# Spare matmuls, an earlier preparation of the first weights and other orders in the first and last rounds of a four-layer graph kernel

### What does this kernel compute?

```python
def _gat_heads(x, adj, W, a):            # layer 0, 4 heads, then again with 1 head
    Wh = jnp.einsum('bnf,hfo->bhno', x, W)
    f1 = jnp.einsum('bhno,ho->bhn', Wh, a[:, :O])
    f2 = jnp.einsum('bhno,ho->bhn', Wh, a[:, O:])
    e = f1[:, :, :, None] + f2[:, :, None, :]
    e = jnp.where(e > 0, e, LEAKY_ALPHA * e)
    e = jnp.where(adj[None, None] > 0, e, NEG_INF)
    return jnp.einsum('bhnm,bhmo->bhno', jax.nn.softmax(e, axis=-1), Wh)
...
x = _layernorm(x + _L0_gnn_ref(x, adj, ...))   # attention, elu, attention, elu, ffn, layernorm
x = _layernorm(x + _L1_gnn_ref(x, adj, ...))   # 8-head masked attention
x = _layernorm(x + _L2_gnn_ref(x, adj, ...))   # summed messages
x = _layernorm(x + _L3_gnn_ref(x, adj, ...))   # attention, output beside its input
```

### Which lines change?

Five things change. TensorE gets steps F, 42 in its HEAD string and 31 in its TAIL string; each is two products of the identity with the identity (512 columns each) into a PSUM bank that no stage reads. The attention vectors of the heads are loaded to one partition and spread to all by four products with a row of ones into PSUM, instead of by a broadcast load. The head weights come in four loads, one for each head, and their dot products run head by head, ahead of the masks. The strings HEAD and TAIL of all five engines have another order. The string ORDER of the loop and the loop's own steps are as before.

```diff
@@ -35,11 +35,11 @@
 
 
 HEAD = {
-    "pe": "AAAAAAAAAAAAXAABABBBBABBBBAAXBABXAAAAAAAASBAACBBBCBABBCCAXBCACBBACBAAAACCAAACCAAC",
-    "dve": "SSAASXASAASAAAXAASAAAAABBSBABBAABBABSAASAABBAAABBABBBAAABAACBBBBBAABABACACBCCXAACBCCBAAABABABCAAABCCCACXBB",
-    "act": "ASAAXASAAXAASAAAAAAAAAASAASBABBBSBXABAABAAABBAAAAAABAAAABAAACABBBBCBAAAXBCBCAAAABBAAACAAABCCCAACCAAAACB",
-    "pool": "SAAAXXAAAAABBBAXBAAAACBAABABBCAAAXACA",
-    "sp": "SSABXXSSXXSXXABXCAX",
+    "pe": "SFFFFFFFFFAFAFFFFFFFFFFFFFFFFAAFFFAFFAAAAAAAAFABBABBAFFFBBBFAAFBBBAFXAAAAAABAAFBBBBAABCACCCBCCBAAFXABBCBACABACACCXAAAAFCXFA",
+    "dve": "SSSAAASAASAAASAAAAAAABAABABBBABBSAAAAAAAABASABABABBBBABBCBBBABXASBACBCCAABCCCACBAXABBBABBACXAXBAABAABCCCAC",
+    "act": "ASAAAASAASASAAXAAAAAAAAXAASAXBBBABBABAABAAAAABAABAAAAAAABBABBAXBCBABCSCCAABAAAABCAAABBCCACBACCAAABAAACA",
+    "pool": "SAAAAAXAAABBABXBAAAABAAABCBCBAAAAAXCX",
+    "sp": "SSXSXSXSXXABXBAXCAX",
 }
 
 ORDER = {
@@ -51,11 +51,11 @@
 }
 
 TAIL = {
-    "pe": "BBBBADBCADBDBDCCACACDBCBBDADBAACACACAADCCAACDBBBDCBDBCDDCBCBCCDBBBCDCCDABCCCDDCDCCDCDDCCCDDCCDCCDCDDDDDDDDDD",
-    "dve": "DBBBBABADCADDDDBBDABCCCCACACACBBDBABDAADDBABADCABAACDCCDBCDDDCDBBBDBDABDDBDBCCCCCCCBDDBBDBCBBDBBCDCBCDCCDDDDDDDDDCDCCCCCCDDDDCDCCDCDCDDDDDDDDDDDDDDDDDD",
-    "act": "BBBADBBACDAACBCACDBADABBCDDAAADACABCADCCAAACAAABCBDDCBBDBCBCCBDDBCBCABDDCDCCDCBBCCDDCCDCDDCDDCCCCDDCCDDDDDDDDDD",
-    "pool": "BABACBBDDCAAAABCCBBCDBCDCDACDCDD",
-    "sp": "ABCBDCCDDD",
+    "pe": "BABBDCBACBCDDDBCBACADCBDABBACAABAADACCAACCDBCDFBBCDBCBDCDCBDCCBFDCDFBBBDFFFCCBCDCDFCFFFFCFFFDCCCDCCDDDDFCCCDFCCFFCDDFFDFDADDFFFFFDDFDFFFFDD",
+    "dve": "DCABBABDDBABDDBDBDCAACCCABACCACABBABADADABBDDCADBABCDCDCBDCDCDBBBDBDBDDDCDCBBCCCCCBDDDDBBBDCBBBDCBCBCDDCCDDDCCDDDCDCDCCACDCDDDCDCDCDCDDDDDDDDDDDDDDDDDD",
+    "act": "DBACBBABCDBAACCBADDAABDDAACAABBAABADAACCCDCACABACDBCDBBBBDCCCDBDBDCDBBCADDCCCCBBCCDCDCCDDCCDDDCCDCCDCDDDDDDDDDD",
+    "pool": "ABACBDBBCAAADABBACCBDCBDCCCDDCDD",
+    "sp": "CBDBCCDDAD",
 }
 
 
@@ -80,15 +80,16 @@
         yield from stage
 
 
-def pipeline(eng, key, groups, setup, x, a, b, c, d):
+def pipeline(eng, key, groups, setup, x, a, b, c, d, spare=None):
 
     end = groups - 1
+    fill = [{"F": spare(n, order[key].count("F"))} if spare else {} for n, order in enumerate((HEAD, TAIL))]
     take(HEAD[key], S=setup(), X=series(x(0, True), x(1), x(2), x(3)), A=series(a(0, True), a(1), a(2)),
-         B=series(b(0, True), b(1)), C=c(0, True))
+         B=series(b(0, True), b(1)), C=c(0, True), **fill[0])
     with eng.Fori(4, groups) as g:
         take(ORDER[key], X=x(g), A=a(g - 1), B=b(g - 2), C=c(g - 3), D=d(g - 4))
     take(TAIL[key], A=a(end), B=series(b(end - 1), b(end)), C=series(c(end - 2), c(end - 1), c(end)),
-         D=series(d(end - 3), d(end - 2), d(end - 1), d(end)))
+         D=series(d(end - 3), d(end - 2), d(end - 1), d(end)), **fill[1])
 
 
 class Banks:
@@ -287,6 +288,7 @@
         ht = rpair("heads", [P, H0 * C, G])
 
         eps = sb("eps", [P, 1], F32)
+        ones = sb("ones", [1, P], F32)
 
         xt1 = sb("xt1", [P, 2, C, G], F32R)
         qkv = sb("qkv", [P, 4 * C * G], F32)
@@ -304,7 +306,7 @@
 
         raw_wh = work[:, late:late + 2048].rearrange("p (h c n) -> p h c n", h=H0, c=C)
         raw_wp = work[:, late:late + 2048].rearrange("p (k c n) -> p k c n", k=4, c=C)
-        raw_a = work[:, late + 2048:late + 4096].rearrange("p (h k n) -> p h k n", h=H0, k=2)
+        row_a = work[0:1, late + 2048:late + 4096].rearrange("p (h n) -> p h n", h=H0)
         raw_wf = work[:, late + 2048:late + 3072].rearrange("p (k c n) -> p k c n", k=2, c=C)
         raw_wm = work[:, late + 3072:late + 4096].rearrange("p (k c n) -> p k c n", k=2, c=C)
         assert late + 4096 <= WORK
@@ -314,6 +316,7 @@
         junk = [pt1[:, n // 2, n % 2 * D:n % 2 * D + D] for n in range(2 * T)]
 
         psum = ctx.enter_context(nc.psum_tensor("psum", [P, 8, 512], F32))
+        raw_a = psum[:, 2:2 + H0, :].rearrange("p h (k n) -> p h k n", k=2)
 
         def ring(name, i, uses):
             return Banks(psum[:, i:i + 2, :], [sem(f"{name}_full{k}") for k in range(2)],
@@ -323,7 +326,9 @@
 
 
 
-        raw_heads, raw_att, raw_out, raw_att2 = sem("raw_heads"), sem("raw_att"), sem("raw_out"), sem("raw_att2")
+        raw_heads, raw_att = [sem(f"raw_heads_{h}") for h in range(H0)], sem("raw_att")
+        ones_set, att_spread = sem("ones_set"), sem("att_spread")
+        raw_out, raw_att2 = sem("raw_out"), sem("raw_att2")
         raw_ffn, raw_proj, raw_msg, raw_last = sem("raw_ffn"), sem("raw_proj"), sem("raw_msg"), sem("raw_last")
         adj_loaded = sem("adj_loaded")
         const_loaded = sem("const_loaded")
@@ -427,9 +432,12 @@
         def _(sp):
             def setup():
 
-                sp.dma_start(raw_wh, io["w_heads"].rearrange("h (c p) n -> p h c n", p=P)).then_inc(raw_heads, 16)
-                yield
-                sp.dma_start(raw_a, io["a_heads"].rearrange("(a h) (k n) -> a h k n", a=1, k=2).broadcast_to([P, H0, 2, D])).then_inc(raw_att, 16)
+                sp.dma_start(row_a, io["a_heads"].rearrange("(a h) n -> a h n", a=1)).then_inc(raw_att, 16)
+                w_h = io["w_heads"].rearrange("h (c p) n -> p h c n", p=P)
+                for h in range(H0):
+                    sp.dma_start(raw_wh[:, h:h + 1], w_h[:, h:h + 1]).then_inc(raw_heads[h], 16)
+                    if h == 1:
+                        yield
                 yield
                 sp.dma_start(raw_wo, io["w_out"].rearrange("(k p) n -> p k n", p=P)).then_inc(raw_out, 16)
                 sp.dma_start(raw_ao, io["a_out"].rearrange("(a k n) -> a k n", a=1, k=2).broadcast_to([P, 2, D])).then_inc(raw_att2, 16)
@@ -592,7 +600,8 @@
 
             def setup():
 
-                act.wait_ge(raw_heads, 16)
+                for loaded in raw_heads:
+                    act.wait_ge(loaded, 16)
                 sc_.activation(wh[0][:, :, :, :], raw_wh, ACT.Copy).then_inc(heads_rounded, 1)
                 yield
                 act.wait_ge(raw_out, 16)
@@ -796,15 +805,22 @@
             ch_s = Chain(dve, set_chain, 0)
             ch_s.start(0)
 
-            def dot_products(sem, pairs, slots):
+            def dot_products(sem, pairs, slots, done=0):
 
                 for n, (w, a, out) in enumerate(pairs):
                     ve.tensor_tensor_reduce(slots[n % len(slots)], w, a, 1.0, 0.0, ALU.mult, ALU.add, out).then_inc(sem, 1)
                     if n % len(slots) == len(slots) - 1:
-                        dve.wait_ge(sem, n + 1)
+                        dve.wait_ge(sem, done + n + 1)
 
             def setup():
 
+                ve.memset(ones[:, :], 1.0).then_inc(ones_set, 1)
+                dve.wait_ge(att_spread, H0)
+                for h in range(H0):
+                    dve.wait_ge(raw_heads[h], 16)
+                    dot_products(att_dots, [(raw_wh[:, h, c, :], raw_a[:, h, k, :], wa[:, c, k * H0 + h:k * H0 + h + 1])
+                                            for c in range(C) for k in range(2)], junk, 4 * h)
+                yield
                 dve.wait_ge(pool_set, 10)
                 ve.memset(same[0:NODES, 0:NODES].bitcast(F32), 1.0).then_inc(mask_set, 1)
                 ve.memset(same[NODES:P, NODES:P].bitcast(F32), 1.0).then_inc(mask_set, 1)
@@ -823,11 +839,6 @@
                 ch_s.link(ve.tensor_tensor(tmpc[:, 2:3], tmpc[:, 0:1], tmpc[:, 1:2], ALU.mult))
                 ch_s.link(ve.tensor_scalar(row_ok[:, :], tmpc[:, 2:3], 0.0, 1.0, ALU.mult, ALU.add))
                 yield
-                dve.wait_ge(raw_heads, 16)
-                dve.wait_ge(raw_att, 16)
-                dot_products(att_dots, [(raw_wh[:, h, c, :], raw_a[:, h, k, :], wa[:, c, k * H0 + h:k * H0 + h + 1])
-                                        for c in range(C) for h in range(H0) for k in range(2)], junk)
-                yield
                 dve.wait_ge(heads_rounded, 1)
                 ve.tensor_tensor(wh[1][:, :, :, :], raw_wh, wh[0][:, :, :, :].bitcast(F32),
                                  ALU.subtract).then_inc(heads_set, 1)
@@ -1131,7 +1142,25 @@
 
             def setup():
 
+                pe.wait_ge(ones_set, 1)
+                pe.wait_ge(raw_att, 16)
+                for h in range(H0):
+                    te.matmul(psum[:, 2 + h, :], ones[0:1, :], row_a[:, h, :], start=True, stop=True).then_inc(att_spread, 1)
                 yield from ()
+
+            def spare(tail, times):
+
+                if tail:
+                    RA.acquire(pe, groups, 0)
+                else:
+                    pe.wait_ge(pool_set, 10)
+                bank = RA.bank(0) if tail else RD.bank(0)
+                for n in range(times):
+                    if n:
+                        yield
+                    for k in range(2):
+                        te.matmul(bank.rearrange("p (a n) -> p a n", a=4), ident[:, :],
+                                  bc(ident[:, :].rearrange("p (a n) -> p a n", a=1), [P, 4, P]), start=True, stop=True)
 
```

(2 more changed lines are left out.)

### What does the profiler show before the change?

How to read it: one execution, slowest core, us unless ns; L and a number is a source line. 1 busy time by engine, 2 the same in 40 slices (tenths; PEclk the granted TensorE clock), 3 DMA queues, 4 the chain that set the end, 5 groups by cost and what they waited for, 6 DMA issues and landing times.

```text
span 1373.1 us, 39083 instructions
## 1 busy us (share of the span) xinstructions
PE 1243.5 (91%) x13632; PEld 1160.1 (84%) x13632; DVE 1113.6 (81%) x2780; ACT 884.6 (64%) x2695; POOL 559.4 (41%) x507
## 2 busy tenths in 40 slices
PE   1677999999999999999999999999999999999874
PEld 1566999998988999999889999989889999998863
DVE  4556788888888888889888888898888888897653
ACT  2435667666777676766776767667776766667431
POOL 3223444444444434444344444444444344443310
PEclk9979999999999999999999999999999999999965
DMA  6110111111111101010111110111111011100000
GB/s 197 54 32 20 37 36 33 32 40 35 34 42 42 42 27 42 31 42 27 42 42 42 31 38 31 42 31 38 42 42 42 27 36 36 42 27 21 21 13 15
DMA packets 58859, 53.01 MB, mean 39 GB/s; under 512 B 4592, under 2 KB 58416, under 8 KB 58704
## 3 DMA queue, kind: packets, MB, share of 16 engines
q1 hardware_dynamic: 58336, 51.92, 12.8%
q0 software_dynamic: 496, 0.73, 0.3%
HBM read 40.05 MB, written 8.39 MB: 35 GB/s over the span
## 4 chain that ended last, share of the span: by engine, by line
PE 72%; issue 11%; POOL 6%; DVE 5%; ACT 4%; DMA 1%; POOLq 0%; ACTq 0%; SPq 0%; DVEq 0%
PE psum L1128 18%; PE psum L1129 16%; PE psum L1130 16%; POOL hid_lo L553 3%; POOL att_lo L550 3%; PE psum L1285 2%; PE psum L1244 2%; PE psum L1364 2%; PE psum L1348 2%; PE psum L1155 2%; PE psum L1166 2%; PE psum L1335 1%; PE psum L1175 1%; ACT att_hi L708 1%; PE psum L1143 1%
## 5 line engine op out<-in xcount | busy, mean ns | idle before, releaser
L533 POOL TENSOR_TENSOR heads_lo<-work,heads_hi 128x512 fp32r<-128x512 f32 x128 | 168.1, 1324 | 199.4 <-ACT heads_hi L677 199.4
L886 DVE TENSOR_SCALAR work<-work 128x256 f32<-128x256 f32 x256 | 165.7, 697 | 7.8 <-ACT work L685 5.3
L1128 PE MATMUL psum<-share,w_heads_hi 128*128 128x256 f32 x512 | 158.3, 309 | 5.0 <-DVE work L946 2.8
L1128 PE MATMUL psum<-w_out_hi,heads_hi 128*128 128x258 f32 x512 | 150.9, 295 | 0.2 <-POOL heads_lo L533 0.2
L1129 PE MATMUL psum<-w_out_lo,heads_hi 128*128 128x258 f32 x512 | 145.5, 284 | 0.0
L1130 PE MATMUL psum<-share,w_heads_lo 128*128 128x256 f32 x512 | 145.4, 284 | 0.0
L1130 PE MATMUL psum<-w_out_hi,heads_lo 128*128 128x258 f32 x512 | 145.3, 284 | 0.0
L1129 PE MATMUL psum<-share,w_heads_hi 128*128 128x256 f32 x512 | 145.3, 284 | 0.0
L668 ACT ACTIVATE work<-psum 128x512 f32<-128x512 f32 x128 | 76.2, 596 | 77.0 <-PE psum L1130 76.8
L872 DVE BATCH_NORM_STATS2 work<-work 128x6 f32<-128x256 f32 x320 | 119.2, 414 | 4.7 <-POOL work L583 1.5
L683 ACT ACTIVATE work<-work,eps 128x2 f32<-128x2 f32 x160 | 46.4, 290 | 93.5 <-DVE work L877 93.5
(11 more groups left out here) (206 smaller groups left out, 4534.2 us busy)
## 6 DMA issues: line engine op xcount, KB each, us to landing
work<-x_dram SPq DMA_DIRECT2D x64, 256.0 KB, 2.7
work<-xT_dram SPq DMA_DIRECT2D x32, 256.0 KB, 2.6
x_swapped<-x_dram SPq DMA_DIRECT2D x64, 128.0 KB, 2.9
out_dram<-work SPq DMA_DIRECT2D x32, 256.0 KB, 2.2
qkv<-qkv SPq DMA_DIRECT2D x64, 64.0 KB, 2.0
work<-w_heads_dram SPq DMA_DIRECT2D x1, 1024.0 KB, 5.7
work<-a_heads_dram SPq DMA_DIRECT2D x1, 1024.0 KB, 8.5
qkv<-w_out_dram SPq DMA_DIRECT2D x1, 1024.0 KB, 14.9
```

The lines of the kernel that those rows point to most:

```text
L533: po.tensor_tensor(ht[1][:, C * h:C * h + C, :], hf[h % 2], ht[0][:, C * h:C * h + C, :].bitcast(F32), ALU.subtract).then_inc(ht_lo, 1)
L886: add[t](ve.tensor_scalar(dst[:, t, :], src[:, t, :], mv[:, t, 0:1], rs[:, t, 0:1], ALU.subtract, ALU.mult))
L1128: te.matmul(out, lhs[0], rhs[0], start=start, stop=False)
```

### How fast was the old version?

| | before |
|---|---|
| time, median of 3 runs | 1375.51 us (1375.4 to 1376.41) |
| time of the profiled execution | 1374.87 us |
| span of the profiled execution | 1373.1 us |
| TensorE matmul busy | 1243.5 us (91%) |
| VectorE busy | 1113.6 us (81%) |
| ScalarE busy | 884.6 us (64%) |
| GpSimd busy | 559.4 us (41%) |
| mean granted TensorE clock | 0.973 |

### What happened to the run time?

New time over old: 0.9895, so faster.

| | before | after |
|---|---|---|
| time, median of 4 runs each | 1375.95 us (1375.4 to 1376.41) | 1361.12 us (1360.04 to 1363.11) |
| ratio to before, 95% interval | | 0.9895 (0.9882 to 0.9907), about 14.4 us less |
| time and span of the profiled execution | 1374.87 and 1373.1 us | 1363.11 and 1361.3 us |
| TensorE matmul busy | 1243.5 us (91%) | 1268.1 us (93%) |
| mean granted TensorE clock | 0.973 | 0.990 |

The profiled execution after the change is the slowest of its four runs, so its span shows 11.8 us of the gain, not 14.4.

The account below looks back on a forecast made before the run. The prediction took chains of short waits between engines to bound the first and last rounds, the only ones the change could affect. It summed 1375.5 - 8 (head) - 5 (tail) + 1 (overruns) = 1363.5 us, predicting 1363 us, 8 in 10 between 1352 and 1373.

Parts of the forecast that it names:

- The loop is untouched, so only the first and last rounds can change: Loop of 28 rounds: TensorE busy almost throughout, so only rounds to about 160 us and from about 1280 us can change.
- The dot products of the first weights move forward about 2 us, behind four products of about 7 us: Kernel start: VectorE's first sixteen dots wait for four one-partition products (7 us), not the 1 MB broadcast; about 2 us earlier.
- A second set of sixteen dots goes behind more of stage A, 4 us: First rounds, 30.39 to 37.24 us: dots ahead of the copy of share move behind more of stage A, gaining 4 us.
- The split of the head weights into a high and a low part moves ahead, 2 us: First rounds, chain to the copy of share: the split of the head weights moves ahead, gaining another 2 us.
- The spare steps bring 2 us in the head: First rounds, clock 0.50 around 70 us: spare products keep it up and shorten PE's part of the chain, about 2 us.
- Net 8 us in the head: First rounds: gains of the moved steps and the clock, less some lost as later stages wait for weights; net 8 us.
- The tail gains 5 us from the clock, and the orders count nothing: Last rounds: full clock shrinks PE's busy time by perhaps 9 us, half on the chain, 5 us; no order gain counted.
- Overruns cost 1 us, and the other side would be spare steps in front of ready products: Head and tail: overruns cost 1 us; other side, half-clock spare steps delay ready products, about 1380 us; slower: 0.10.

### Why was the prediction right, and where its steps were not?

The forecast was 1363 us (1352 to 1373), faster; measured were 1361.12 us, 14.4 us under the kernel before, whose loop did not change (1012.78 and 1012.66 us between the same two steps).

The main cause is the spare products. They are products of the identity with itself that TensorE runs in its waits in the first and last rounds, and they keep its granted clock up there, where it fell to 0.50 before. With all of them taken out and everything else kept, the kernel took 1373.58 us, a ratio of 0.9975 to before; with them 0.9895. That is 11.0 of the 14.4 us. The steps of the last group, run alone in the same order, took 29.1 us before at a mean granted clock of 0.56 and 24.1 us after at 0.93; with the spare products taken out of the last rounds alone they took 28.3 us at 0.56. The Trainium skill, "TensorE: Matmul & The Clock Gate", Part 1, says that the default state is throttled and that activity releases it; the traces agree: the last group's 256-column products were 0.21 us apart without spare products in the last rounds and 0.12 us apart with them. They did not release it in every execution, as is told at the end.

Point by point, each step of the prediction in short:

- "The loop is untouched, so only the first and last rounds can change": right.
- "The dot products of the first weights move forward about 2 us, behind four products of about 7 us": right in size. The four took 7.16 us, and stage A's first product, which needs the dots, went from 18.24 to 15.79 us. It came from their place ahead of the masks. With the old 1 MB broadcast put back the dots began at 9.62 us and the first product at 15.71 us, so the small load and its four one-partition products brought nothing to that moment. That kernel took 1363.75 us, a ratio of 0.9915, and whether its 2.8 us over the full change are noise is open.
- "A second set of sixteen dots goes behind more of stage A, 4 us": wrong. Those dots still ran directly in front of the step that they held up, VectorE's copy of `share` into the operand of the head products, from 25.90 to 32.75 us. The copy started 4.5 us earlier (32.75 instead of 37.24 us), but with all spare steps taken out it still started 2.4 us earlier (34.82 us), as much as the first product; the other 2.1 us are TensorE's shorter steps between. So the moved dots gave nothing there.
- "The split of the head weights into a high and a low part moves ahead, 2 us": wrong. The split (2.28 us on VectorE) was not the last to end there; with it gone, VectorE waited 2.83 us for ScalarE's exponentials instead of 0.62.
- "The spare steps bring 2 us in the head": too small. Traces give 3.6 us, times 2.6 to 5.2 us. With only the head's spare steps taken out the ratio was 0.9914 instead of 0.9895; with the tail's out as well it was 0.9975, against 0.9937 with only the tail's out. Of this, 2.1 us are won by the first head product (38.44 us instead of 40.55). Further on the mechanism is argued only: from 60 to 80 us the mean granted clock was 0.69 before, and 0.74 both in the full change and with all spare steps out.
- "Net 8 us in the head": about right, for partly other reasons. Against the profiled execution before, a fixed step near 210 us came 7 to 11 us earlier in the traces with new orders and spare steps, and with the old tail put behind the new head the kernel took 1366.5 us, a ratio of 0.9924, 10.5 us. The orders and the setup bring 5.5 us of it in the traces. 2.4 us come from the start, the rest late: from the first product of stage A in the third group to that in the fourth, the kernel before took 42.8 us (97.06 to 139.85 us), the new order without spare steps 38.6 us (94.94 to 133.54).
- "The tail gains 5 us from the clock, and the orders count nothing": the net is right, 4.7 us in the traces from a fixed step near 1220 us to the end, and both terms are mis-sized. The spare steps give 7.6 us by the traces and 5.8 to 8.4 by the times, and the new tail orders alone cost 3.2: without spare steps the new tail took 150.4 and 151.0 us, the old one 147.6 and 147.3. By the times that cost is 1.8 us, with intervals that overlap (0.9937 and 0.9924). That the new orders suit products at full speed is an argument; the old orders with all of the spare steps were not tried.
- "Overruns cost 1 us, and the other side would be spare steps in front of ready products": no net cost was seen. Taking the spare steps out of the head or of the tail made the kernel slower each time, by about 2.6 and 5.8 us; what single overruns cost was not measured.

So it is in part luck that the sum of 12 us was near the measured 14.4 us: a gain from orders that was set too high (about 6 us net, against 2.3 to 3.4) stood beside a gain from the clock that was set too low (about 6 us net, against 11).

### What carries over to other kernels?

Where a pipeline fills and drains, look at TensorE's granted clock as well as at its waits: here a chain of short products between the waits of other engines ran mostly at half speed, and products in the gaps that nothing reads gave back more than new orders did (11.0 against 3.4 us). Try them in the rounds ahead of the chain too: 13 steps in the last chain of the kernel before gave 2.2 us, the 31 steps through the new tail 5.8 to 8.4. The orders differ between the two, so the number of steps is not shown to be the reason. To price a moved step, ask which engine ends last once it is gone; the split of 2.3 us that moved ahead on VectorE gave nothing, since ScalarE ended later anyway. Orders and clock have to be measured together, as in the traces the new tail orders lost 3 us without the spare steps.

### What did the runs show of the hardware that was not expected?

The clock was not the same in two executions of the same steps. The full change and the kernel without its tail spare steps have the same head, and their TensorE timelines nearly agree until 34 us: three spare steps at 29.8 us, then a wait of 2.73 us. Then the full change ran at half speed:

```profile
29.81 1.66 PE L1162 MATMUL psum<-ident 128*128 128x512 f32 x6
34.19 0.55 PE L1220 MATMUL psum<-pt,work 64*128 64x128 f32 x1 [2.73 <-DVE share L945]
...
36.20 2.07 PE L1162 MATMUL psum<-ident 128*128 128x512 f32 x4
```

and the kernel without its tail spare steps at full speed:

```profile
29.80 1.65 PE L1162 MATMUL psum<-ident 128*128 128x512 f32 x6
34.18 0.34 PE L1220 MATMUL psum<-pt,work 64*128 64x128 f32 x1 [2.73 <-DVE share L945]
...
35.27 1.19 PE L1162 MATMUL psum<-ident 128*128 128x512 f32 x4
```

The latter reached stage D's probability transposes near 210 us at 202.06 us, the full change at 205.75. So a single trace of such a head is uncertain by some 4 us, and comparisons need several. The Trainium skill, "TensorE: Matmul & The Clock Gate", Part 1, says that the number of slow products at kernel start is run-variable; these two traces show such a difference behind a wait in the middle of the work.

The tail shows the same. With the 31 spare steps of the tail in place, the last group's 256-column products ran 0.12 us apart in the profiled execution of the full change and 0.21 us apart in that of the kernel without the head's spare steps, and from the last group's x2 transposes to the end it took 24.1 us at a mean granted clock of 0.93 and 26.5 us at 0.79. With the tail's spare steps taken out it was 28.3 us at 0.56. So the spare products raised the clock there in both, but did not secure it.

A granted clock of 1.00 in the record of a stretch also did not mean full speed of its products. Before the change it stood at 1.00 from 40 to 50 us, while products were 0.21 us apart until 46.9 us and 0.12 us apart behind that, as this stretch and timeline of PE of the kernel before show:

```profile
40.00:50.00 10.00, 7.53 (x46) 6.98 (x44) 4.29 (x8) 3.36 (x7) 0.94 (x1) 1.00 0.53 159
...
46.48 0.41 PE L1129 MATMUL psum<-share,w_heads_hi 128*128 128x256 f32 x1
46.70 0.41 PE L1130 MATMUL psum<-share,w_heads_lo 128*128 128x256 f32 x1
46.91 0.33 PE L1128 MATMUL psum<-share,w_heads_hi 128*128 128x256 f32 x1
47.08 0.28 PE L1129 MATMUL psum<-share,w_heads_hi 128*128 128x256 f32 x1
47.20 0.28 PE L1130 MATMUL psum<-share,w_heads_lo 128*128 128x256 f32 x1
```
